# A graph network, LSTM and attention kernel on one core: the attention layer fed from a feature-major sum y

## The chip, the cores and the metric

The kernel runs on one core of one Trainium2 chip. The metric is the device time of one execution, in microseconds (us). Engines are named PE (TensorE), ACT (ScalarE), DVE (VectorE), POOL (GpSimd) and SP (SyncE, which issues the loads and stores here).

## What is computed

`x` is [128 batches, 128 nodes, 128 features] in float32, `adj` is [128, 128]. Cut to what matters:

```python
h = relu(einsum('ts,bsh->bth', adj, x @ Wg0 + bg0))
h = relu(einsum('ts,bsh->bth', adj, h @ Wg1 + bg1))
for p in range(1, 5):                       # windows of p nodes
    last = lstm_last(Wih[p-1], Whh[p-1], ..., windows of h)
    h[:, idx, :] = last                     # idx: last node of each window
x = layernorm(x + h)                        # the first norm
Xq, Xv = x @ W_lin.T, x @ W_val.T           # 4 heads of 32
e = sum(leaky_relu(Xq[:, src] + Xq[:, dst]) * a) + log(adj[src, dst] + 1e-8)
attn = softmax of e over the edges of one source node
Y = segment_sum(attn * Xv[:, dst], by src)
out = layernorm(x + Y @ W_out.T)            # the second norm
```

## The kernel before

The 128 batches are cut into 32 tiles of `BT = 4` batches. The state h lies by feature (features on the partitions, nodes and batches along the row) as a sum of two parts, `hT_hi` and `hT_lo`, which a fast matmul can take. The program has two halves, and each engine runs `first` (`front`) and then `second` (`back`), in program order, held together by semaphores.

**The front.** A pipeline over the 32 tiles makes the two graph layers and the LSTM of windows of one node. Then come the LSTM passes for p = 2, 3 and 4 (`phases[1:]`). The pass for p = 4 is the last. It works on 8 LSTM tiles of 16 batches (4 tiles of `BT` each), two at a time, so in four pairs. A pair has 4 steps t, and each step has one item for each of its two tiles, s = 0 and 1: `from_input` and, for t > 0, `from_state` on PE (L434 to L436, L448 to L452), the gate activations and the tanh on ACT (L540, L528), and on DVE the products and sums of the cell (L765, L768, L775), the product that gives h (L782) and its cut into hi and lo (L753, L755). A pair's first items (t = 0) have no `from_state` and no L765 and L775. `tiles_done` counts finished LSTM tiles.

**The back.** `slot(n)` is one step of a pipeline over the tiles, for n from -3 (`FIRST`) to `tiles + LAG + 2`, with `LAG = 12`. The order on each engine is that in which `slot` is written. A tile k passes these steps:

- POOL adds hi and lo (`sum_halves`, L922). PE turns the sum, so that nodes lie on the partitions (`turn_h`, L981). DVE adds x (`residual`, L1181) and takes the statistics (`stats_in`, L1188). POOL makes 1/std and the shift from them (`factors`, L943 to L961). ACT applies both (`normalize_x1`, L1122). PE turns x1 back (`turn_x1`, L988) and ACT copies it (`x1_turned`, L1148).
- PE projects queries and values (`project`, L996), ACT takes the hi parts (`query_hi` L1109, `value_hi` L1113), DVE the lo parts (`query_lo` L1193, `value_lo` L1198), PE gathers queries by edge (`gather`, L1005 and L1006), ACT does the leaky ReLU (L1144), PE the scores (`edge_scores`, L1015).
- Every 8 tiles DVE runs a softmax in eight steps, in four slots, with the exponential on ACT (L1128). PE turns it (`attention_by_edge`), ACT copies it out (`attention_out`, L1105).
- 12 slots later: `value_gather` (L1040, L1041), `weight_values` (DVE, L1234), `sum_by_source` (L1057), `copy_yT` (L1140), `output` (L1068), `add_mixed` (DVE, L1240), `stats_out` (L1246), `factors` again, and `normalize_out` (two batches on ACT, L1134, two on POOL, L928).

In the first norm's path everything waits for the last of it: `project(n)` needs `x1T`, which needs `normalize_x1(n)`, which ACT does in slot n - 1 behind `value_hi(n - 1)`.

Of the kernel before, what the change touches and what calls it, by code (L numbers as in the profile page):

```python
# [7 lines left out]
F32 = mybir.dt.float32  # L8
# [4 lines left out]
P = 128  # L13
# [12 lines left out]
Part = namedtuple("Part", "S CREDIT phases sync gpsimd tensor scalar vector")  # L26

# [37 lines left out]
class Tables:  # L65


    def __init__(self, sb, HEADS, E):
# [13 lines left out]
        self.minus_half = sb("minus_half", [P, 2, BT])  # L82


def front(nc, sb, sem, tables, hT_hi, hT_lo, ident, adj_sb, psum, x, adj, Wg0, bg0, Wg1, bg1, Wih, Whh, bih, bhh,
# [56 lines left out]
    bias = sb("bias", [P, SKIPS * GATES])  # L142
# [33 lines left out]
             "row_edges onehots wT_psum wT_ready adj_psum adj_done eps_done log_done diag_done log_psum log_ready ends_ready sames shifted caps")  # L176
# [92 lines left out]
    def run_tensor(pe):  # L269
# [150 lines left out]
        for ph in phases[1:]:  # L420
            for it in range(ph.iters):
# [37 lines left out]
    def run_scalar(act):  # L459
# [63 lines left out]
        for ph in phases[1:]:  # L523
            for it in range(ph.iters):
# [31 lines left out]
    def run_vector(dve):  # L556
# [66 lines left out]
        def ends_and_sames():  # L623
# [6 lines left out]
            dve.tensor_tensor(same_b[:, 0:E - 1], sorted_row[:, 0, 1:E], sorted_row[:, 0, 0:E - 1], ALU.is_equal).then_inc(S["sames"], 1)  # L630

# [92 lines left out]
        for n in range(SLOTS):  # L724
# [16 lines left out]
        for ph in phases[1:]:  # L741
            for it in range(ph.iters):
# [15 lines left out]
                for tile, t, k, forgets in ph.body():  # L758
# [3 lines left out]
                    c = cell[s][:, 0:ph.width]  # L762
                    if t > 0:
# [30 lines left out]
def back(nc, sb, sem, tables, before, hT_hi, hT_lo, ident, psum, x, a, src, out):  # L794
# [5 lines left out]
    B = x.shape[0]  # L800
    tiles = B // BT
# [7 lines left out]
    RING = LAG + 6  # L809
    X_RING = 2  # L810
    FIRST, LAST = -3, tiles + LAG + 3
# [6 lines left out]
    x1T = sb("x1T", [P, 2, TW])  # L818
# [11 lines left out]
    rstd = sb("rstd", [P, 2, 2, BT])  # L830
    shift = sb("shift", [P, 2, 2, BT])
# [513 lines left out]
```

## Time and profile before

| | |
|---|---|
| median of 3 runs | 957.97 us (957.38 to 958.12) |
| the profiled execution, its own time | 958.21 us |
| its span, first to last instruction | 956.4 us |
| PE busy | 895.3 us, 94% |
| DVE busy | 691.9 us, 72% |
| ACT busy | 637.8 us, 67% |
| POOL busy | 208.6 us, 22% |
| mean granted TensorE clock | 0.985 |

The profile gives each instruction's engine, line, start and duration. PE's busy share counts the modelled ends of pipelined matmuls, so it overstates how full PE is; the idle time in front of an instruction, and what ended it, say more. Starts are counted from the first instruction. The front lasts until about 634 us, the back from there.

### The profile page before, as it was taken

The page shows a single profiled execution, that of the slowest core. Times are in us where ns is not written, and L with a number is a line of the kernel's source. Part 1 is how long each engine was busy: PE and PEld are TensorE (multiplying, and loading weights), DVE is VectorE, ACT ScalarE, POOL GpSimd, SP SyncE. Part 2 cuts the span into 40 slices and gives each one's busy share as a digit, 9 for nine tenths or more (in the row PEclk, how much of TensorE's full clock was granted, in tenths as well). Part 3 has the DMA queues.
Part 4 walks back from the last instruction along what each step waited for, and adds up shares of the span by engine and source line. Part 5 has one row for each costly group of instructions (what it writes and reads, how often), then busy time and mean ns, then how long its engine had stood idle before and what let it go on. Part 6 is the DMA issues. An engine that isn't in the chain of part 4 may idle for free.

```text
span 956.4 us, 15626 instructions
## 1 busy us (share of the span) xinstructions
PE 895.3 (94%) x5523; PEld 774.2 (81%) x5523; DVE 691.9 (72%) x1365; ACT 637.8 (67%) x1170; POOL 208.6 (22%) x568
## 2 busy tenths in 40 slices
PE   7999999979999999999999999968879999999895
PEld 6898998858777889999987778847757888888684
DVE  5878888877777787777877776754556786776764
ACT  2777887766767766676766566646766677766354
POOL 0000000000000000000001000026655666776665
PEclk9999999999999999999999999988999999999998
DMA  4212111000000000000000000001111122221122
GB/s 108 76 45 67 56 57 51 5 1 22 1 1 1 1 1 1 1 1 1 1 1 0 1 1 1 1 22 34 46 44 35 56 63 61 57 68 34 53 59 67
DMA packets 56701, 28.67 MB, mean 30 GB/s; under 512 B 2705, under 2 KB 56625, under 8 KB 56625
## 3 DMA queue, kind: packets, MB, share of 16 engines
q1 hardware_dynamic: 55248, 27.47, 10.1%
q8 instruction: 45, 0.74, 0.3%
q10 hardware_dynamic: 1376, 0.22, 0.1%
q14 instruction: 32, 0.25, 0.1%
HBM read 19.29 MB, written 8.39 MB: 29 GB/s over the span
## 4 chain that ended last, share of the span: by engine, by line
PE 60%; ACT 7%; DVE 6%; POOL 4%; issue 3%; DVEq 0%; ACTq 0%; POOLq 0%
PE psum L434 8%; PE psum L435 8%; PE psum L436 7%; PE psum L996 6%; PE psum L452 6%; PE psum L448 6%; PE psum L449 6%; PE psum L1057 4%; PE psum L1068 2%; ACT x_kept L1122 2%; PE psum L1040 2%; PE psum L988 2%; POOL rstd L959 1%; PE psum L1015 1%; ACT work L540 1%
## 5 line engine op out<-in xcount | busy, mean ns | idle before, releaser
L540 ACT ACTIVATE work<-psum,bias 128x512 f32<-128x512 f32 (+1 forms) x408 | 234.1, 622 | 30.4 <-PE psum L452 29.8
L922 POOL TENSOR_TENSOR hsum<-hT_hi,hT_lo 128x512 f32<-128x512 f32 x32 | 41.8, 1308 | 519.0 <-DVE hT_lo L755 519.0
L434 PE MATMUL psum<-hT_hi,w_hi 128*128 128x512 f32 (+1 forms) x408 | 147.9, 362 | 2.9 <-ACT work L540 2.2
L435 PE MATMUL psum<-hT_lo,w_hi 128*128 128x512 f32 (+1 forms) x408 | 147.7, 362 | 0.0
L436 PE MATMUL psum<-hT_hi,w_lo 128*128 128x512 f32 (+1 forms) x408 | 146.5, 359 | 0.0
L528 ACT ACTIVATE work<-work 128x512 f32<-128x512 f32 (+1 forms) x112 | 63.8, 570 | 102.7 <-DVE work L775 69.2
L782 DVE TENSOR_TENSOR work<-work 128x512 f32<-128x512 f32 (+1 forms) x112 | 68.5, 612 | 52.0 <-ACT work L528 52.0
L448 PE MATMUL psum<-hs_hi,w_hi 128*128 128x512 f32 (+1 forms) x288 | 103.9, 361 | 2.0 <-DVE hs_hi L753 1.8
L452 PE MATMUL psum<-hs_lo,w_hi 128*128 128x512 f32 (+1 forms) x288 | 104.1, 362 | 0.0
L449 PE MATMUL psum<-hs_hi,w_lo 128*128 128x512 f32 (+1 forms) x288 | 103.1, 358 | 0.0
L434 PEld LDWEIGHTS psum<-hT_hi,w_hi 128*128 128x128 f32 x408 | 76.7, 188 | 17.0 <-ACT work L540 5.4
L436 PEld LDWEIGHTS psum<-hT_hi,w_lo 128*128 128x128 f32 x408 | 76.8, 188 | 10.5
L435 PEld LDWEIGHTS psum<-hT_lo,w_hi 128*128 128x128 f32 x408 | 76.6, 188 | 9.7
L768 DVE TENSOR_TENSOR work<-work 128x512 f32<-128x512 f32 (+1 forms) x112 | 69.3, 619 | 20.8 <-ACT work L540 20.8
L483 ACT ACTIVATE work<-psum,bias 128x512 f32<-128x512 f32 x96 | 64.8, 682 | 15.2 <-PE psum L344 15.0
L996 PE MATMUL psum<-w_qv,x1T 128*128 128x128 f32 x512 | 67.1, 287 | 3.0 <-ACT x1T L1148 3.0
L996 PEld LDWEIGHTS psum<-w_qv,x1T 128*128 128x128 f32 x512 | 62.9, 200 | 5.8 <-ACT x1T L1148 5.7
L1234 DVE TENSOR_TENSOR va<-psum,attn 128x512 f32<-128x512 f32 x64 | 42.8, 683 | 32.2 <-PE psum L1041 32.1
L1057 PE MATMUL psum<-from_node,va 128*128 128x128 f32 x512 | 63.2, 276 | 2.0 <-DVE x_kept L1240 2.0
L1122 ACT ACTIVATE x_kept<-y,shift,rstd 128x128 f32<-128x128 f32 x128 | 52.7, 483 | 16.3 <-POOL shift L961 16.3
L448 PEld LDWEIGHTS psum<-hs_hi,w_hi 128*128 128x128 f32 x288 | 54.1, 188 | 11.3 <-DVE hs_hi L753 4.6
L452 PEld LDWEIGHTS psum<-hs_lo,w_hi 128*128 128x128 f32 x288 | 54.0, 188 | 10.6 <-DVE hs_lo L755 4.1
(186 smaller groups left out, 1947.4 us busy)
## 6 DMA issues: line engine op xcount, KB each, us to landing
work<-x SPq DMA_DIRECT2D x32, 256.0 KB, 2.8
x_res<-x SPq DMA_DIRECT2D x32, 256.0 KB, 2.8
out<-x_kept SPq DMA_DIRECT2D x32, 256.0 KB, 2.3
work<-L_gnn_Wih SPq DMA_DIRECT2D x4, 256.0 KB, 3.0
work<-L_gnn_Whh SPq DMA_DIRECT2D x3, 256.0 KB, 2.9
bg_all<-L_gnn_bg ACTq DMA_DIRECT2D x2, 64.0 KB, 5.2
edge_row_i<-L_gnn_src SPq DMA_DIRECT2D x1, 128.0 KB, 5.6
adj_sb<-adj SPq DMA_DIRECT2D x1, 64.0 KB, 3.0
```

The costliest lines, as they stand in the source:

```text
L434: pe.matmul(out, w_hi[:, w, g, :], xh, start=True, stop=False)
L435: pe.matmul(out, w_hi[:, w, g, :], xl, start=False, stop=False)
L436: mm = pe.matmul(out, w_lo[:, w, g, :], xh, start=False, stop=(t == 0))
L448: pe.matmul(out, w_hi[:, w, g, :], hh, start=False, stop=False)
L449: pe.matmul(out, w_lo[:, w, g, :], hh, start=False, stop=False)
L452: pe.matmul(out, w_hi[:, w, g, :], hl, start=False, stop=True).then_inc(gate_psum[g], 1)
L540: op = act.activation(gate[s][g][:, 0:ph.width], psum[:, 4 * s + g, 0:ph.width], ACT.Tanh if g == G else ACT.Sigmoid, bias=bias[:, b:b + 1])
L768: op = dve.tensor_tensor(i_g, gate[s][I][:, 0:ph.width], gate[s][G][:, 0:ph.width], ALU.mult)
L782: dve.tensor_tensor(h_full[s][:, 0:ph.width], gate[s][O][:, 0:ph.width], tanh_c[s][:, 0:ph.width], ALU.mult).then_inc(S["h_mul"], 1)
L996: mm = pe.matmul(psum[:, bank, b * P:(b + 1) * P], x1T[:, k % 2, b * P:(b + 1) * P], w, start=True, stop=True)
L1057: mm = pe.matmul(psum[:, sum_bank(k), b * P:(b + 1) * P], va[:, k % 2, c, b * P:(b + 1) * P], from_node[:, c, :], start=(c == 0), stop=(c ...
L1122: op = act.activation(x1_kept[:, k % RING, b, :], y[:, k % 2, b, :], ACT.Identity, bias=shift[:, at, 0, b:b + 1], scale=rstd[:, at, 0, b:b ...
```

## The change

1. A new input, `x_by_feature`, holds x with features first, laid out so by the host. SP loads it into a ring of 4 (`x_add`) for all 32 tiles, ahead of the stores.
2. `make_y(k)` on POOL adds hi and lo into `h_sum` and then x, and writes `y_by_feature`. Both lie where `hT_hi` and `hT_lo` lie. Tiles 0 to 23 are made while the last LSTM pass runs, as soon as their states are done; tiles 24 to 31 in slots 0 to 7.
3. The projections read `y_by_feature` directly. The mean is taken out by centring the weights (`centre_back_weights`, four DVE instructions in the front). The 1/std goes onto the query (hi and lo) and onto the attention weights (`edge_rstd`, from two small matmuls and three DVE instructions per group of 8 tiles). `turn_x1`, `x1_turned`, `residual` and `normalize_x1` are gone. PE turns y once (`turn`), ACT copies it out (`read_turned`), DVE takes the statistics from the copy.
4. `query_hi` is done by DVE for the first 12 tiles, by ACT in four pieces after that. `query_lo` and `add_mixed` are four DVE instructions instead of one. `attention_out` moves from ACT to DVE.
5. The turns, statistics and factors of tiles 0 and 1 and the query of tile 0 are done inside the last pair of the LSTM (`entry`), and the back starts at slot 0, not -3.

```diff
+        def make_y(k):
             blocks = last_pass.batches // BT
             pool.wait_ge(FS["tiles_done"], last_pass.tiles_before + k // blocks + 1 + before.CREDIT)
             cols = slice(k * TW, (k + 1) * TW)
-            pool.tensor_tensor(hsum[:, k % 2], hT_hi[:, cols].bitcast(F32), hT_lo[:, cols].bitcast(F32), ALU.add).then_inc(S["hsum_ready"], 1)
+            both = h_sum[:, cols]
+            pool.tensor_tensor(both, hT_hi[:, cols].bitcast(F32), hT_lo[:, cols].bitcast(F32), ALU.add).then_inc(S["h_summed"], 1)
+            pool.wait_ge(x_loaded[k % X_RING], 16 * (k // X_RING + 1))
+            pool.wait_ge(S["h_summed"], k + 1)
+            pool.tensor_tensor(y_by_feature[:, cols].rearrange("p (b t) -> p b t", b=BT), both.rearrange("p (t b) -> p b t", b=BT),
+                               x_add[:, k % X_RING], ALU.add).then_inc(S["y_made"], 1)
...
-        for n in range(FIRST, LAST):
+        tail = (last_pass.batches // BT) * 2
+        for k in range(tiles - tail):
+            make_y(k)
+        factors(-2)
+        factors(-1)
+        for n in range(LAST):
             if has(n - 3 - LAG) and not late(n - 3 - LAG):
                 normalize_out(n, n - 3 - LAG)
-            if has(n + 3):
-                sum_halves(n + 3)
             if has(n + 2) or has(n - 2 - LAG):
                 factors(n)
+            if n < tail:
+                make_y(tiles - tail + n)
...
                 for tile, t, k, forgets in ph.body():
+                    ending = in_last_pair(ph, it, k)
+                    if ending and t == 1:
+                        entry.turned(pe, k % 2)
                     from_input(tile, t, k)
+                    if ending and t == 0:
+                        entry.turn(pe, k % 2)
+                    if is_last(ph, it, k):
+                        pe.wait_ge(S["gates_read"], ph.items_after - 1 + CREDIT)
+                        entry.query(pe)
                     if t > 0:
                         from_state(k, forgets)
...
         def project(k, bank, w, free, made):
-            pe.wait_ge(S["xT_ready"], k + 1)
             if k:
                 pe.wait_ge(free, k)
             for b in range(BT):
-                mm = pe.matmul(psum[:, bank, b * P:(b + 1) * P], x1T[:, k % 2, b * P:(b + 1) * P], w, start=True, stop=True)
+                mm = pe.matmul(psum[:, bank, b * P:(b + 1) * P], y_of(k, b), w, start=True, stop=True)
             mm.then_inc(made, 1)
...
         def query_lo(k):
             dve.wait_ge(S["q_hi"], k + 1)
-            dve.tensor_tensor(xq_lo[:, :, :], by_bank(Q), xq_hi[:, :, :].bitcast(F32), SUB).then_inc(S["xq_ready"], 1)
+            for b in range(BT):
+                op = dve.scalar_tensor_tensor(out=xq_lo[:, b, :], in0=psum[:, Q, b * P:(b + 1) * P], scalar=scale_of(k, b),
+                                              in1=xq_hi[:, b, :].bitcast(F32), op0=ALU.mult, op1=SUB)
+            op.then_inc(S["xq_ready"], 1)
```

POOL, from its last set-up instruction to its first `factors`. Before:

```order
L267 MEMSET first_row 1x3
L922 TENSOR_TENSOR hsum<-hT_hi,hT_lo 128x512 x2
L943 TENSOR_TENSOR diff<-stats 128x4
L944 TENSOR_TENSOR mean_sum<-stats 128x4
L945 TENSOR_TENSOR m_sum<-stats 128x4
```

And of the change (24 pairs of these two additions in all, the first and the last shown):

```order
L278 MEMSET first_row 1x3
L971 TENSOR_TENSOR h_sum<-hT_hi,hT_lo 128x512
L974 TENSOR_TENSOR y_by_feature<-h_sum,x_add 128x512
...
L971 TENSOR_TENSOR h_sum<-hT_hi,hT_lo 128x512
L974 TENSOR_TENSOR y_by_feature<-h_sum,x_add 128x512
```

Where two POOL instructions of this size stood ahead of the first `factors`, 48 stand now.

PE, from the last LSTM item to the projection of tile 1. Before (L449 and L452 are the item's last; L981 and L988 turn, L996 projects, L1005 and L1006 gather):

```order
L449 MATMUL psum<-hs_hi,w_lo 128x512
L452 MATMUL psum<-hs_lo,w_hi 128x512
L981 MATMUL psum<-ident,hsum 128x128 x8
L988 MATMUL psum<-ident,x_kept 128x128 x4
L996 MATMUL psum<-w_qv,x1T 128x128 x8
L981 MATMUL psum<-ident,hsum 128x128 x4
L1005 MATMUL psum<-ends,xq_hi 128x256
L1006 MATMUL psum<-ends,xq_lo 128x256
```

And of the change (L1049 projects, L1042 turns, L1066 and L1067 gather, L1076 scores):

```order
L461 MATMUL psum<-hs_hi,w_lo 128x512
L464 MATMUL psum<-hs_lo,w_hi 128x512
L1049 MATMUL psum<-w_qv,y_by_feature 128x128 x4
L1042 MATMUL psum<-ident,y_by_feature 128x128 x4
L1066 MATMUL psum<-ends,xq_hi 128x256
L1067 MATMUL psum<-ends,xq_lo 128x256
...
L1049 MATMUL psum<-w_qv,y_by_feature 128x128 x8
L1076 MATMUL psum<-leaky,a_wide 32x256 x4
L1042 MATMUL psum<-ident,y_by_feature 128x128 x4
```

The two turns of tiles 0 and 1 and the query of tile 0 have left this place for the last pair, and a slot has one turn instead of two.

## Rows read from the trace of the kernel before

**Rows 1.** Busy time by stage (length, PE, PEld, DVE, ACT, POOL, clock): pair 3, last pass.
```profile
560.50:598.50 38.00, 38.00 (x163) 30.20 (x162) 27.58 (x45) 25.19 (x40) 0.00 (x0) 1.00 0.00 1
```
**Rows 2.** Timeline, DVE and POOL where pair 1 ends (start us, us, instruction).
```profile
520.48 0.69 DVE L755 TENSOR_TENSOR hT_lo<-work,hT_hi 128x512 fp32r<-128x512 f32 x1
...
521.35 3.26 POOL L922 TENSOR_TENSOR hsum<-hT_hi,hT_lo 128x512 f32<-128x512 f32 x2 [519.04 <-DVE hT_lo L755]
521.69 1.77 DVE L768 TENSOR_TENSOR work<-work 128x512 f32<-128x512 f32 x1
523.39 1.50 DVE L753 CAST hT_hi<-work 128x512 fp32r<-128x512 f32 x1
```
**Rows 3.** Timeline, DVE and PE from the end of pair 2 to that of pair 3.
```profile
559.82 0.69 DVE L755 TENSOR_TENSOR hT_lo<-work,hT_hi 128x512 fp32r<-128x512 f32 x1
...
572.10 0.43 DVE L753 CAST hs_hi<-work 128x512 fp32r<-128x512 f32 x1
...
576.30 0.40 PE L448 MATMUL psum<-hs_hi,w_hi 128*128 128x512 f32 x1
...
597.90 0.69 DVE L755 TENSOR_TENSOR hT_lo<-work,hT_hi 128x512 fp32r<-128x512 f32 x1
```
**Rows 4.** Groups by line (count, busy us, mean ns, idle before).
```profile
L922 POOL TENSOR_TENSOR hsum<-hT_hi,hT_lo 128x512 f32<-128x512 f32 x32 | 41.8, 1308 | 519.0 <-DVE hT_lo L755 519.0
L493 ACT ACTIVATE hT_hi<-psum 128x512 fp32r<-128x512 f32 x32 | 35.0, 1095 | 0.3 <-PE psum L397 0.3
L507 ACT ACTIVATE hT_hi<-psum 128x512 fp32r<-128x512 f32 x32 | 19.2, 599 | 9.0 <-PE psum L380 9.0
L948 POOL TENSOR_SCALAR minus_mean<-mean_sum 128x4 f32<-128x4 f32 (+1 forms) x48 | 10.8, 225 | 0.0
L605 DVE TENSOR_SCALAR_CACHE_REDUCE count_i<-key_row,key_col 128x256 f32<-128x256 f32 x2 | 1.0, 477 | 0.0
```
**Rows 5.** Timeline, PE and DVE from the LSTM's end to tile 1's gather.
```profile
633.26 0.39 PE L452 MATMUL psum<-hs_lo,w_hi 128*128 128x512 f32 x1
...
637.38 0.69 DVE L755 TENSOR_TENSOR hT_lo<-work,hT_hi 128x512 fp32r<-128x512 f32 x1
638.71 0.87 DVE L1188 BATCH_NORM_STATS2 stats<-y 128x6 f32<-128x128 f32 x4
656.98 0.37 PE L1005 MATMUL psum<-ends,xq_hi 128*128 128x256 f32 x1
```
**Rows 6.** Timeline, POOL: one `factors` of an entering tile and the `hsum` behind it.
```profile
653.23 0.20 POOL L943 TENSOR_TENSOR diff<-stats 128x4 f32<-128x4 f32 x1 [4.70 <-DVE stats L1188]
...
656.41 1.29 POOL L922 TENSOR_TENSOR hsum<-hT_hi,hT_lo 128x512 f32<-128x512 f32 x1
```
**Rows 7.** Timeline, ACT: `query_hi` of tiles 1, 9 and 12 (one each slot).
```profile
655.11 0.60 ACT L1109 ACTIVATE xq_hi<-psum 128x512 fp32r<-128x512 f32 x1 [0.76 <-PE psum L996]
...
700.72 0.60 ACT L1109 ACTIVATE xq_hi<-psum 128x512 fp32r<-128x512 f32 x1 [0.76 <-PE psum L996]
...
725.82 0.60 ACT L1109 ACTIVATE xq_hi<-psum 128x512 fp32r<-128x512 f32 x1 [0.51 <-PE psum L996]
```
**Rows 8.** Timeline, PE: one full slot, from projection to projection.
```profile
763.58 1.95 PE L996 MATMUL psum<-w_qv,x1T 128*128 128x128 f32 x16
...
769.98 0.61 PE L988 MATMUL psum<-ident,x_kept 128*128 128x128 f32 x4
770.35 0.37 PE L1005 MATMUL psum<-ends,xq_hi 128*128 128x256 f32 x1
...
771.79 1.95 PE L996 MATMUL psum<-w_qv,x1T 128*128 128x128 f32 x16
```
**Rows 9.** Timeline, DVE: two softmax scans of one size.
```profile
698.95 0.67 DVE L1208 TENSOR_TENSOR_SCAN row_a<-cap_f,rows 128x256 f32<-128x256 f32 x1
...
702.85 1.58 DVE L1211 TENSOR_TENSOR_SCAN row_b<-cap_b,row_a 128x256 f32<-128x256 f32 x1
```
**Rows 10.** Timeline, PE after an idle stretch in slot 10.
```profile
714.10 1.11 PE L988 MATMUL psum<-ident,x_kept 128*128 128x128 f32 x4 [3.92 <-DVE y L1181]
```

More of the change, by code:

```diff
@@ L26 @@
 Part = namedtuple("Part", "S CREDIT phases sync gpsimd tensor scalar vector")
+Entry = namedtuple("Entry", "turn turned query read stats scale_query")
 class LstmPhase:
@@ L534, in run_scalar @@
                     s = k % 2
+                    if in_last_pair(ph, it, k) and t == 0:
+                        entry.read(act, s)
                     for g in ((I, G, O) if t == 0 else (F, I, G, O)):
@@ L791, in front, with back @@
     return Part(S, CREDIT, phases, run_sync, run_gpsimd, run_tensor, run_scalar, run_vector)
-def back(nc, sb, sem, tables, before, hT_hi, hT_lo, ident, psum, x, a, src, out):
-    B = x.shape[0]
-    tiles = B // BT
+def back(nc, sb, sem, tables, before, hT_hi, hT_lo, y_by_feature, h_sum, ident, psum, xt, a, src, out):
+    tiles = xt.shape[0]
     TW = BT * P
@@ L1083, in slot @@
             if has(n + 2):
-                turn_h(n + 2)
+                turn(n + 2)
             if has(n):
@@ L1144, in leaky_relu @@
             act.activation(leaky[:, h], psum[:, Z + h, :].rearrange("p (b e) -> p b e", b=2), ACT.Prelu, alpha=SLOPE).then_inc(S["leaky_ready"], 1)
[L1146 to L1148 removed]
         def slot(n):
[L1151 to L1152 removed]
             if has(n):
[L1154 removed]
+                if not scaled_by_vector(n):
+                    query_hi(n)
                 value_hi(n)
[L1156 to L1157 removed]
             g, quarter = softmax_at(n)
@@ L1249, in slot @@
         def slot(n):
+            if n > 0 and n % GT == LAG % GT and has(n - LAG):
+                attention_out((n - LAG) // GT)
             if has(n - 2 - LAG):
@@ L1296, in program @@
         with ExitStack() as room:
-            second = back(nc, lambda name, shape, dt=F32: room.enter_context(nc.sbuf_tensor(name, shape, dt)), sem, tables, first,
-                          hT_hi, hT_lo, ident, psum, x, a, src, out)
+            second, entry = back(nc, lambda name, shape, dt=F32: room.enter_context(nc.sbuf_tensor(name, shape, dt)), sem, tables, first,
+                          hT_hi, hT_lo, y_by_feature, h_sum, ident, psum, xt, a, src, out)
             block = ctx.enter_context(nc.Block())
@@ L1304, in _ @@
                 second.sync(sp)
+            @block.tensor
+            def _(pe):
+                first.tensor(pe, entry)
+                second.tensor(pe)
+            @block.scalar
+            def _(act):
+                first.scalar(act, entry)
+                second.scalar(act)
+            @block.vector
+            def _(dve):
+                first.vector(dve, entry)
+                second.vector(dve)
             @block.gpsimd
```

306 lines of the change are left out of this document (177 added, 129 removed).

## The prediction

> **What bounds the kernel now.** I read the busy time by stage first, then the timelines at the seams. In the last LSTM pass PE is full: in pair 3 it is busy for all of 38.0 us, while DVE works 27.6 us and POOL nothing [rows 1]. The back has three regimes. At its entry PE stands: its last LSTM matmul starts at 633.26, DVE ends the states at 638.07, and the gather of tile 1 comes only at 656.98 [rows 5]. From there to tile 9 a slot takes 5.7 us, (700.72 - 655.11) / 8 [rows 7], by the loop of the first norm (value_hi, normalize_x1, turn, copy, project). Later a slot takes 8.2 us, 771.79 - 763.58, and PE has no gap in it [rows 8]. So work taken from PE counts there, and at the entry and in the early slots the length of the chain.
>
> **The new load on POOL.** The part I look at hardest is make_y. Tiles 0 to 23 are 48 POOL instructions of 128x512, and they come as three bursts of 16, at the starts of pairs 2, 3 and 4. Before, only two of that size ran there, and the trace shows what they did: DVE's L768 took 1.77 us and its cast L753 1.50 us [rows 2], where the same took 0.69 and 0.43 [rows 2, 3]. So each POOL instruction held a DVE instruction up by 1.08 us, and the second got its turn although DVE's cast was ready: the two engines took turns. In the back one of two scans of a size took 1.58 us, the other 0.67 [rows 9], an excess of nearly the same size. Pair 2 took 39.34 us (559.82 - 520.48) and pair 3, without POOL, 38.08 (597.90 - 559.82) [rows 2, 3]: two POOL instructions made the pass 1.26 us longer.
>
> The Trainium skill has the rule for this (SBUF — State Buffer, Who interferes with whom): a DVE instruction with two SBUF inputs contends with a GpSimd instruction that reads SBUF, and the one that comes second blocks fully. The trace agrees, with 1.08 us each. Every DVE product and sum of the cell has two inputs in SBUF, so by this rule all of them are open to it; a change that judged POOL's time as free would be wrong.
>
> **The sum, part by part.** Against the profiled execution's own 958.21 us:
>
> 1. *The bursts.* After the end of pair 2 DVE does 16 instructions from 560.51 to 572.53, 12.0 us [rows 3]. Taking turns with POOL, each costs its own time (five of 0.69 and one of 0.43 in an item, 0.65 on average) and one delay. The first addition of a tile is L922's, delay 1.08. The second reads h_sum at a step of four numbers, and no row shows POOL doing that. From below it costs the same 1.08. From above, ACT's L493, which writes with that step, took 1095 ns where L507 took 599 [rows 4]; 1308 ns times that ratio is 2.39 us, a delay of 2.16. I take 1.25, near the lower end, since L922 is the row of the same engine and only one of three operands is strided. So 8 x (1.73 + 1.90) = 29.0 us in place of 12.0, 17.0 late. Behind the burst there is slack: the cast of 572.10 ends at 572.53 and its matmul starts at 576.30 [rows 3], 3.8 us. Each burst then costs 13.2 us, three 39.7. With 1.08 for both it would be 8 x 3.46 - 12.0 - 3.8 = 11.9, or 35.7; at the measured 0.63 an instruction, 48 x 0.63 = 30.2; with 2.16, 8 x 4.54 - 15.8 = 20.5, or 61.5. The two sums of before are gone: -1.3.
> 2. *Work moved into pair 4.* Two copies on ACT (0.6 each, as L507 [rows 4]), two sets of statistics on DVE (0.87 each [rows 5]) and the query's four matmuls on PE (0.9, half of L996's 1.8 between its start and the next line's [rows 8]), in a pair whose slack the burst has used: +3.9. Nothing hides it; the scaling of the query lies beside from_state.
> 3. *The front.* Four small DVE instructions with a wait of PE behind them; L605 is the nearest, 0.48 us for twice the width [rows 4]. +1.0, at most 2.
> 4. *The entry.* In the new order tile 0 needs nothing more after the LSTM. DVE ends the states at 638.07, cuts value_lo(0) (0.6, a DVE instruction's pace), takes statistics of tile 2 (0.8), scales and cuts query 1 (0.7 + 0.9): gather(1) at about 641.2 against 656.98 [rows 5]. -15.8.
> 5. *Slots 1 to 12.* The norm's loop is gone. Late next is POOL: a factors took 3.18 us, 656.41 - 653.23 [rows 6]; three small instructions of it go, each like L948 with 0.225 [rows 4], so 2.5 stay; behind it stands a make_y in slots 0 to 7, 1.29 + 1.46 + 0.1. A slot is then 5.35 us: the query of tile 3 at 639.5 + 2.5 + 2.85 + 2.5 = 647.4, that of tile 9 at 679.5. Before it was 700.72 [rows 7], so 21.2 in all, 5.4 of them new. From tile 9 to 12 it took 25.1 us [rows 7]; I put 18.5, since normalize_x1 and the turn that waited for it leave these slots but the softmax chain stays: -6.5. Together -11.9. DVE's query_hi (0.7 for 12 tiles) lies in time that residual leaves and in DVE's idle.
> 6. *Slots 12 to 31.* PE loses one turn of four matmuls, 0.37 us from 769.98 to 770.35 [rows 8]. 19 x 0.37 = -7.0. ACT's and DVE's pieces (query_hi in four; query_lo and add_mixed in four, +0.2 each by 0.87 for four pieces [rows 5] against 0.69 for one whole [rows 3]) come in place of normalize_x1, x1_turned and residual, and neither engine fills its slot; their cover is the 8.2 us of PE.
> 7. *The end.* From tile 31 to the end PE no longer covers DVE: add_mixed +0.2 in some of its slots, and attention_out's three DVE instructions: +2.0, between 0 and 3.
>
> SP: 32 loads now go out ahead of all stores, but the last needs y_made of slot 4 while the first store comes in slot 15; POOL has no queue of its own. Nothing waits.
>
> Sum: 39.7 - 1.3 + 3.9 + 1.0 - 15.8 - 11.9 - 7.0 + 2.0 = +10.6, so 968.8, and the median of the runs stands 0.2 below the profiled execution: **968.6 us**. About 0.2% is what a measurement of this kernel can tell from no change.
>
> A second page bears on the open price. The Trainium skill (GPSIMD Engine Reference, Performance pitfalls for Q7 kernels) gives about 2.9 cycles an element instead of 1.9 for reads stepping over more than 8 bytes, half as much again. As an estimate by that page the second addition would take 1.9 us, each burst some 3 us more, the whole 978. No run here shows it yet.
>
> **The rivals.**
>
> *Linear (chance 0.15).* A long burst costs no more for each instruction than the two did, 0.63 us, since DVE has 10.4 us idle in a pair [rows 1]. Then 30.2 in place of 39.7: 959.1. Against it: the two fell on one wait for the tanh, and a burst of 16 outlasts the slack.
>
> *POOL yields, faster (0.18).* make_y has two waits in each tile, and if DVE uses them to go first, POOL runs mostly in DVE's idle 10.4 us a pair. 16 instructions hold the port for 17.3 us (1.08 each); 6.9 us are left over, 3.8 are slack, 3.1 a burst, 9.3 in all: 968.6 - 39.7 + 9.3 = 938.2. It decides for faster from about 9 us a burst downwards. Against it stand the alternation in rows 2; for it, that only two instructions are seen there, back to back and without a wait between.
>
> *The clock and the stride (0.17).* PE, held back in a burst, stands some 3 to 5 us in each item. After 3.92 us idle the trace shows its next four matmuls in 1.11 us [rows 10] where they took 0.61 [rows 8], the 1.2 GHz level of the clock in place of 2.4. If this comes on top, each burst is followed by some us at half speed, 3 x 3; with the upper price of the stride (61.5) the sum reaches 990 to 999.
>
> The forecast itself has 0.50, over 961 to 980. That the change doesn't do what it says (POOL finishing a burst so late that turn and query wait) needs 39 us for a burst of 29, and is in the third rival.
>
> **How the numbers follow.** The likeliest time is the forecast's. The range must leave out no more than 2 in 10: it gives up most of the faster rival and the far end of the third, and goes from 950 to 992. Faster by over 0.2% is the second rival and the part of the linear one in which the gains are some 5 us larger than summed: 0.18 + 0.06 = 0.24. Within 0.2%: 0.05, from the linear one. Slower: 0.71.
>
> **What the profile should show.** In pairs 2 to 4 DVE's cell instructions of 1.7 us and more while POOL's two additions run, POOL bursts near 29 us, and pairs of about 51 us instead of 38. The strided addition's own mean, against 1.29. After the LSTM's last matmul the gather of tile 1 about 8 us later, not 24. Slots of 5.3 us until tile 9, bounded by POOL, and 7.85 us later. I am wrong if the pairs stay under 44 us, or if the back does not become some 33 us shorter.

## The result, and the profile after

The changed kernel takes 973.92 us (median of 4 runs, 973.46 to 974.41), the kernel before in the same comparison 957.67 us (956.97 to 958.12). The ratio is 1.017, with a 95% interval from 1.0156 to 1.0185: slower by 16.3 us, where 968.6 had been forecast. The profiled execution took 973.46 us, its span is 971.6 us and its mean granted clock 0.976, against 956.4 and 0.985 before.

The page of the changed kernel: the busy line, and the strips of DVE, POOL and the granted clock in 40 slices of 24.3 us.

```profile
PE 891.9 (92%) x5411; PEld 766.5 (79%) x5411; DVE 752.2 (77%) x1555; ACT 587.5 (60%) x1086; POOL 264.5 (27%) x552
...
DVE  5888888877878777777778878698767797887774
POOL 0000000000000000000004628093795455556655
PEclk9999999999999999999999897979999999999998
```

ACT has lost 50 us of work and PE 3, DVE has gained 60 and POOL 56. The POOL strip shows the new bursts in slices 22 to 28, and the clock falls under 0.9 in three of the same slices (23, 25 and 27).

The same stretch by pairs: busy time by stage of the changed kernel (length, PE, PEld, DVE, ACT, POOL, clock, DMA share, GB/s), from one pair's first finished tile to the next. PEld is PE's loading of weights. These are pairs 2, 3 and 4, and they answer to [rows 1].

```profile
522.42:574.82 52.40, 42.98 (x163) 33.17 (x162) 44.04 (x45) 23.27 (x38) 26.80 (x16) 0.90 0.15 40
574.82:628.29 53.47, 43.92 (x163) 33.58 (x162) 43.27 (x44) 23.59 (x38) 26.79 (x16) 0.87 0.15 40
628.29:680.78 52.49, 43.80 (x189) 34.28 (x188) 45.24 (x57) 24.28 (x41) 33.70 (x30) 0.90 0.14 40
```

Pair 3 took 38 us and PE was busy for all of it. Now a pair takes 52 to 53, PE stands for 9 of them, and DVE is busy for 43 to 45 instead of 27.6, in pairs 2 and 3 with no more instructions than in [rows 1] (45 and 44). The same instructions last longer.

Timeline of DVE and POOL in the changed kernel, at the start of the first burst. It answers to [rows 2]; L807, L787 and L789 are the lines L768, L753 and L755 of before.

```profile
522.42 0.69 DVE L789 TENSOR_TENSOR hT_lo<-work,hT_hi 128x512 fp32r<-128x512 f32 x1
523.03 0.69 DVE L821 TENSOR_TENSOR work<-work 128x512 f32<-128x512 f32 x1
523.29 1.58 POOL L971 TENSOR_TENSOR h_sum<-hT_hi,hT_lo 128x512 f32<-128x512 f32 x1 [520.99 <-DVE hT_lo L789]
523.63 1.78 DVE L807 TENSOR_TENSOR work<-work 128x512 f32<-128x512 f32 x1
525.01 1.82 POOL L974 TENSOR_TENSOR y_by_feature<-h_sum,x_add 128x512 f32<-128x512 f32 x1
525.34 1.78 DVE L787 CAST hT_hi<-work 128x512 fp32r<-128x512 f32 x1
526.79 1.46 POOL L971 TENSOR_TENSOR h_sum<-hT_hi,hT_lo 128x512 f32<-128x512 f32 x1
```

Each DVE instruction waits out one of POOL's, then POOL waits out one of DVE's, and so on: L807 lasts 1.78 us, L787 1.78 instead of 0.42. The burst ends at 551.24, 28.0 us after its start, with this instruction of POOL's own timeline:

```profile
549.73 1.51 POOL L974 TENSOR_TENSOR y_by_feature<-h_sum,x_add 128x512 f32<-128x512 f32 x1
```

The seams of the back, PE's timeline in the changed kernel: the entry (answers to [rows 5]), a slot of tiles 1 to 12 (to [rows 7]), a full slot (to [rows 8]) and the last projection.

```profile
686.47 0.56 PE L1066 MATMUL psum<-ends,xq_hi 128*128 128x256 f32 x1
...
706.82 1.95 PE L1049 MATMUL psum<-w_qv,y_by_feature 128*128 128x128 f32 x16
...
712.27 1.95 PE L1049 MATMUL psum<-w_qv,y_by_feature 128*128 128x128 f32 x16
...
780.01 1.95 PE L1049 MATMUL psum<-w_qv,y_by_feature 128*128 128x128 f32 x16
...
787.74 1.50 PE L1049 MATMUL psum<-w_qv,y_by_feature 128*128 128x128 f32 x12
...
891.63 1.61 PE L1049 MATMUL psum<-w_qv,y_by_feature 128*128 128x128 f32 x13
```

The states end at 683.27 and the gather of tile 1 follows 3.2 us later; before it came 18.9 us later [rows 5]. A slot of the early tiles takes 5.45 us, a full one 7.73. The early one is POOL's, as its timeline shows, which has no gap between `make_y` (L971, L974) and `factors` (seven instructions, the last L1008):

```profile
703.79 1.26 POOL L971 TENSOR_TENSOR h_sum<-hT_hi,hT_lo 128x512 f32<-128x512 f32 x1
705.20 1.52 POOL L974 TENSOR_TENSOR y_by_feature<-h_sum,x_add 128x512 f32<-128x512 f32 x1
706.68 0.20 POOL L994 TENSOR_TENSOR diff<-stats 128x4 f32<-128x4 f32 x1
...
708.25 1.04 POOL L1008 TENSOR_TENSOR rstd<-var_eps,minus_half 128x4 f32<-128x4 f32 x1
709.26 1.27 POOL L971 TENSOR_TENSOR h_sum<-hT_hi,hT_lo 128x512 f32<-128x512 f32 x1
```

Cut at the same events, the 15.2 us between the two spans go like this (us; starts from the two traces; "to here" is after minus before):

| event | before | after | to here | this stage | forecast |
|---|---|---|---|---|---|
| first tile of pair 1 done | 520.48 | 522.42 | +1.9 | +1.9 | +1.0 |
| first tile of pair 4 done | 635.59 | 680.78 | +45.2 | +43.3 | +42.3 |
| gather of tile 1 | 656.98 | 686.47 | +29.5 | -15.7 | -15.8 |
| projection of tile 12 | 724.73 | 742.28 | +17.6 | -11.9 | -11.9 |
| projection of tile 31 | 880.56 | 891.63 | +11.1 | -6.5 | -7.0 |
| end of the span | 956.4 | 971.6 | +15.2 | +4.1 | +2.0 |

### The profile page after: what moved, and what is told of

It reads as the page before. It is cut to its first block, busy times and chain, and to the rows that moved or that the text cites. A ratio compares the mean times of both kernels' runs of the same rounds, so it can differ in the third digit from the quotient of the medians.

```text
span 971.6 us, 15384 instructions
## 1 busy us (share of the span) xinstructions
PE 891.9 (92%) x5411; PEld 766.5 (79%) x5411; DVE 752.2 (77%) x1555; ACT 587.5 (60%) x1086; POOL 264.5 (27%) x552
## 4 chain that ended last, share of the span: by engine, by line
PE 52%; DVE 15%; POOL 6%; issue 4%; ACT 4%; ACTq 0%; DVEq 0%; POOLq 0%
PE psum L446 7%; PE psum L448 6%; PE psum L447 6%; PE psum L464 5%; PE psum L460 5%; PE psum L461 5%; PE psum L1122 4%; PE psum L1049 4%; DVE work L807 2%; PE psum L1133 2%; DVE work L821 2%; PE psum L1105 2%; POOL rstd L1008 1%; ACT work L562 1%; DVE hs_hi L787 1%
## 5 line engine op out<-in xcount | busy, mean ns | idle before, releaser
L562 ACT ACTIVATE work<-psum,bias 128x512 f32<-128x512 f32 (+1 forms) x408 | 231.6, 621 | 23.9 <-PE psum L464 23.3
L971 POOL TENSOR_TENSOR h_sum<-hT_hi,hT_lo 128x512 f32<-128x512 f32 x32 | 50.4, 1574 | 570.9 <-DVE hT_lo L789 570.9
L460 PE MATMUL psum<-hs_hi,w_hi 128*128 128x512 f32 (+1 forms) x288 | 108.7, 377 | 23.4 <-DVE hs_hi L787 23.2
L821 DVE TENSOR_TENSOR work<-work 128x512 f32<-128x512 f32 (+1 forms) x112 | 76.2, 681 | 53.7 <-ACT work L548 53.7
L464 PE MATMUL psum<-hs_lo,w_hi 128*128 128x512 f32 (+1 forms) x288 | 109.2, 379 | 4.6 <-DVE hs_lo L789 4.6
L461 PE MATMUL psum<-hs_hi,w_lo 128*128 128x512 f32 (+1 forms) x288 | 107.2, 372 | 0.0
L446 PEld LDWEIGHTS psum<-hT_hi,w_hi 128*128 128x128 f32 x408 | 77.5, 190 | 17.6 <-ACT work L562 5.4
L807 DVE TENSOR_TENSOR work<-work 128x512 f32<-128x512 f32 (+1 forms) x112 | 78.6, 702 | 15.8 <-ACT work L562 15.8
L448 PEld LDWEIGHTS psum<-hT_hi,w_lo 128*128 128x128 f32 x408 | 77.1, 189 | 10.9
L447 PEld LDWEIGHTS psum<-hT_lo,w_hi 128*128 128x128 f32 x408 | 77.3, 190 | 10.2
L1049 PE MATMUL psum<-w_qv,y_by_feature 128*128 128x128 f32 x512 | 64.0, 278 | 1.9 <-DVE hT_lo L1277 1.9
L1122 PEld LDWEIGHTS psum<-from_node,va 128*128 128x128 f32 x512 | 59.7, 192 | 5.3 <-issue 3.7
L1049 PEld LDWEIGHTS psum<-w_qv,y_by_feature 128*128 128x128 f32 x512 | 61.0, 194 | 2.2 <-DVE hT_lo L1277 2.1
L461 PEld LDWEIGHTS psum<-hs_hi,w_lo 128*128 128x128 f32 x288 | 56.6, 197 | 7.2
```

Of the source, the lines that this page charges most:

```text
L446: pe.matmul(out, w_hi[:, w, g, :], xh, start=True, stop=False)
L447: pe.matmul(out, w_hi[:, w, g, :], xl, start=False, stop=False)
L448: mm = pe.matmul(out, w_lo[:, w, g, :], xh, start=False, stop=(t == 0))
L460: pe.matmul(out, w_hi[:, w, g, :], hh, start=False, stop=False)
L461: pe.matmul(out, w_lo[:, w, g, :], hh, start=False, stop=False)
L464: pe.matmul(out, w_hi[:, w, g, :], hl, start=False, stop=True).then_inc(gate_psum[g], 1)
```

## Experiments

Theory A, the forecast's: a POOL addition of 128x512 that reads SBUF and a DVE instruction take turns, so what counts is how many turns lie on DVE's chain between two items. Its rivals: the pass is longer for another reason in the change (linear cost, POOL's writes, the added DMA or waits, the work moved into pair 4). Except where said, an edit is against the changed kernel. A "pair" is the time from one pair's first finished tile to the next, for pairs 2, 3 and 4. A "quiet pair" is pair 3 of the kernel before, 38.08 us.

### The additions alone, in the kernel before

```diff
+        for k in range(24):
+            pool.wait_ge(FS["tiles_done"], ...)
...
+            pool.tensor_tensor(hsum[:, 0], hT_hi[:, cols].bitcast(F32), hT_lo[:, cols].bitcast(F32), ALU.add).then_inc(S["idle_a"], 1)
+            pool.wait_ge(S["idle_a"], k + 1)
+            pool.tensor_tensor(hsum[:, 1, :].rearrange("p (b t) -> p b t", b=BT), hsum[:, 0, :].rearrange("p (t b) -> p b t", b=BT),
+                               hT_hi[:, cols].bitcast(F32).rearrange("p (b t) -> p b t", b=BT), ALU.add).then_inc(S["idle_b"], 1)
...
         for n in range(FIRST, LAST):
```

> The kernel before, with 48 idle additions on POOL at the places of the change's bursts (24 of two contiguous inputs, 24 with one strided input; their results are not used). Theory A (POOL and DVE take turns at SBUF, a burst of 16 costs the pass 14 to 15 us): 957.7 + 3 x 14.3 = about 1000 us, pairs 2 to 4 of the last pass at 52 to 54 us. Theory B (the longer pass of the change comes from the work and the waits that it puts into the last pair, and from the front): 958 to 965 us.

Measured: 1002.28 us, ratio 1.0467 (1.0452 to 1.0483). The pairs take 53.33, 52.46 and 53.37 us. Its groups on POOL (count, busy, mean ns; the number behind them is idle time before):

```profile
L972 POOL TENSOR_TENSOR hsum<-hsum,hT_hi 128x512 f32<-128x512 f32 x24 | 42.5, 1772 | 1.9
L922 POOL TENSOR_TENSOR hsum<-hT_hi,hT_lo 128x512 f32<-128x512 f32 x32 | 41.8, 1306 | 0.1
L970 POOL TENSOR_TENSOR hsum<-hT_hi,hT_lo 128x512 f32<-128x512 f32 x24 | 36.5, 1520 | 572.1 <-DVE hT_lo L755 568.7 <-POOL hsum L972 0.5
```

Nothing else of the change is in this kernel: no loads of x, no turns or query in pair 4, no other weights. The pass grows by 44.1 us (679.84 - 520.68 against 115.1), the change's by 43.3. The additions alone make the pass what it is. L970 does what L922 does and takes 1520 ns against 1306, since it takes turns with DVE.

### The same writes without the reads

```diff
+            if k < 24:
...
+                pool.memset(both, 0.5).then_inc(S["h_summed"], 1)
...
+                pool.memset(y_by_feature[:, cols], 0.5).then_inc(S["y_made"], 1)
+                return
```

Each addition of tiles 0 to 23 is replaced by three fills of what it wrote, the last of which signals in its place.

> The changed kernel with the 48 additions of tiles 0 to 23 replaced by fills, three for each addition, so that POOL is busy and writes the same places but reads nothing; y of these tiles is left out (a constant stands there). Theory A in the form 'a POOL instruction that reads SBUF holds DVE up': the bursts cost nothing, 973.9 less some 40 = 930 to 937 us. Rival (any POOL instruction, or a busy POOL as such, holds DVE up): bursts of three fills for an addition cost about as much as before, 960 to 975 us.

Measured: 933.23 us, ratio 0.975 (0.9735 to 0.9764). Pairs of 37.97, 39.22 and 40.81 us. DVE and POOL at the start of the second burst:

```profile
559.97 1.11 POOL L975 MEMSET h_sum<- 128x512 f32 x2 [9.23 <-DVE hT_lo L789]
560.54 0.81 DVE L787 CAST hT_hi<-work 128x512 fp32r<-128x512 f32 x1
561.13 0.69 POOL L977 MEMSET h_sum<- 128x512 f32 x1
561.39 0.69 DVE L789 TENSOR_TENSOR hT_lo<-work,hT_hi 128x512 fp32r<-128x512 f32 x1
561.94 1.11 POOL L981 MEMSET y_by_feature<- 128x512 f32 x2
562.00 0.68 DVE L807 TENSOR_TENSOR work<-work 128x512 f32<-128x512 f32 x1
```

POOL is as busy here as in the change's bursts, in the same place and behind the same semaphores, with the same loads of x. L789 and L807, with two inputs in SBUF, keep their 0.69 and 0.68 us; the cast takes 0.81 instead of 0.42. So it is the additions' reads that hold the two-input instructions, and not POOL's being busy, the waits, the DMA or the writes. The writes hold only the cast, and the pass pays little for that: pair 2 is as long as a quiet pair, pair 3 1.1 us longer. The pass takes 118.0 us (639.25 - 521.25); of the change's 158.4 the additions therefore make 40.4, or 0.84 us for each of 48, with what the clock adds (the next run). Pair 4 is 3.1 us longer than before's 37.7: that is the moved work.

### The second addition without its step

```diff
-                               ... both.rearrange("p (t b) -> p b t", b=BT),
+                               ... both.rearrange("p (b t) -> p b t", b=BT),
```

> The changed kernel with h_sum read contiguously in the second addition (the order of y within a tile is then left wrong, the amount of work the same). Theory A: the time that a POOL instruction holds the port is what counts; 1.53 us falls to 1.26, so 24 x 0.27 = 6.5 us less in the bursts and 8 x 0.27 = 2.2 us in the slots that POOL bounds: 965.2 us. Rival (each POOL instruction costs a fixed delay, whatever its length): only the 2.2 us in the slots, 971.7 us.

Measured: 961.29 us, ratio 1.0044 (1.0027 to 1.0061). Pairs of 48.66, 48.66 and 50.45 us, a burst of 25.8. The second addition's group in this kernel, and under it the window behind the burst, as in the stages' view above:

```profile
L974 POOL TENSOR_TENSOR y_by_feature<-h_sum,x_add 128x512 f32<-128x512 f32 x32 | 44.7, 1397 | 4.6
...
552.00:556.00 4.00, 4.00 (x19) 3.19 (x18) 3.68 (x6) 2.43 (x5) 0.00 (x0) 1.00 0.00 0
```

And in the changed kernel, the group and the same window, with one inside the burst:

```profile
L974 POOL TENSOR_TENSOR y_by_feature<-h_sum,x_add 128x512 f32<-128x512 f32 x32 | 53.0, 1655 | 4.6
...
532.00:536.00 4.00, 3.03 (x6) 2.01 (x7) 3.79 (x3) 0.15 (x1) 3.86 (x3) 0.50 0.33 96
...
552.00:556.00 4.00, 4.00 (x11) 3.15 (x12) 3.13 (x6) 2.17 (x4) 0.00 (x0) 0.57 0.23 66
```

With nobody to take turns with, L974 takes 1.53 us with the step (1.52 in the slot shown above) and 1.27 without. That is 0.26 an instruction, 2.1 a burst, and the burst is 28.0 - 25.8 = 2.2 shorter. But the pass is 10.6 us shorter (147.8 against 158.4), which is more than either theory gave: 3.7 us in pair 2, 4.8 in pair 3 and 2.0 in pair 4. The two windows show the rest: behind the burst PE gets 11 matmuls into 4 us in the change and 19 here. PE's timeline in the change shows what came before:

```profile
532.17 0.80 PE L460 MATMUL psum<-hs_hi,w_hi 128*128 128x512 f32 x1 [4.67 <-DVE hs_hi L787]
...
549.92 0.50 PE L460 MATMUL psum<-hs_hi,w_hi 128*128 128x512 f32 x1 [2.76 <-DVE hs_hi L787]
...
551.85 0.50 PE L464 MATMUL psum<-hs_lo,w_hi 128*128 128x512 f32 x1 [1.19 <-DVE hs_lo L789]
...
552.95 0.63 PE L464 MATMUL psum<-hs_lo,w_hi 128*128 128x512 f32 x1
```

PE stands for 2.76 and 1.19 us at the burst's end, and the granted clock falls from 1.00 to 0.57, most of the stretch at the 1.2 GHz level; matmuls of 0.40 us become 0.63. In the kernel without the step PE stands for 1.25 and 0.94 there, and the clock stays at 1.00:

```profile
547.83 0.50 PE L460 MATMUL psum<-hs_hi,w_hi 128*128 128x512 f32 x1 [1.25 <-DVE hs_hi L787]
...
549.50 0.50 PE L464 MATMUL psum<-hs_lo,w_hi 128*128 128x512 f32 x1 [0.94 <-DVE hs_lo L789]
```

The first drop, after 4.67 us, lies inside the burst, where DVE is late and PE waits for it anyway; the one behind the burst has no such cover. At 0.57 for 4 us it costs some 1.7 us, an estimate from the window. Behind the changed kernel's second and third bursts the stages read:

```profile
604.00:608.00 4.00, 3.88 (x9) 3.11 (x10) 3.13 (x7) 1.90 (x4) 0.00 (x0) 0.50 0.20 66
...
657.00:661.00 4.00, 3.23 (x13) 2.37 (x14) 3.83 (x10) 1.23 (x3) 3.61 (x8) 1.00 0.21 66
```

In pair 3 PE had stood for 3.24 and 1.19 us and the low level lasts some 6 us, about 3.1 us lost by the same estimate. In pair 4 it had stood for 1.64 us and nothing is lost. Without the step the clock is at 1.00 behind all three bursts. So the step's own 2.1 us a burst and the clock's 1.7, 3.1 and 0 add up to 3.8, 5.2 and 2.1, near the 3.7, 4.8 and 2.0 by which the pairs are shorter. The first experiment's kernel loses more this way, about 3.0, 1.6 and 3.0 us, and its 44.1 is dearer than the 40.4 above in part for that.

### Fewer in the pass: 16 tiles in the slots

```diff
-        tail = (last_pass.batches // BT) * 2
+        tail = (last_pass.batches // BT) * 4
```

> The changed kernel with tiles 16 to 31 made in slots 0 to 15 and only 0 to 15 in the pass: the burst of pair 4 goes. Theory A: 14 us less in pair 4, and POOL has room in slots 8 to 15 (2.5 us of factors in slots of 6 to 7.7 us): 959 to 962 us. Rival (the last pair is long by the moved turns, statistics and query, or POOL then bounds slots 8 to 15): 966 to 973 us.

Measured: 963.43 us, ratio 1.0064 (1.0049 to 1.0079). That lies between the two expected ranges, 1.4 us above theory A's. The third burst is gone and pair 4 takes 40.69 us instead of 52.49; 11.8 us less, where 14 were expected. The back, from there to the end of the span, is 2.8 longer, 293.6 against 290.8, with a `make_y` now in slots 8 to 15 too. So a burst's 16 additions cost 11.8 in the pass and 2.8 in the slots.

### Out of the burst, into DVE's waits

```diff
+        def gated():
+            plan = []
+            for pair, items in ((1, (0, ..., 6)), (2, (0, ..., 6)), (3, (1, ..., 5))):
...
+                    if t > 0:
+                        gates.append(("fc_done", nf))
+                    gates.append(("c_ready", n + 1))
+                plan += gates[:{1: 12, 2: 12, 3: 8}[pair]]
+            return plan
...
+            if gates:
+                pool.wait_ge(FS[gates[0][0]], gates[0][1])
...
+            if gates:
+                pool.wait_ge(FS[gates[1][0]], gates[1][1])
-        tail = (last_pass.batches // BT) * 2
+        tail = (last_pass.batches // BT) * 4
```

The first wait stands ahead of the first addition, the second ahead of the second. `fc_done` and `c_ready` are semaphores that DVE's cell raises: the first with L804, behind which it may have to wait for ACT's gates, the second when the cell state is done, behind which it waits for ACT's tanh.

> Tiles 16 to 31 in slots 0 to 15, and the 32 additions of tiles 0 to 15 spread over pairs 2 to 4 (12, 12 and 8), each held back until DVE has finished L804 or L814, behind which DVE stands 0.7 us waiting for ACT. Theory A (an addition costs what it overlaps of DVE's ready work): each delays DVE by about 0.5 us and not 1.1, 12 x 0.5 less 3.8 of slack = some 2 us a pair; from the 963.4 of the kernel with 16 tiles in the slots two bursts of 14.3 go and some 6 us come: 941 us, faster than the kernel before. Rival (what counts is the number of additions in the pass, wherever they start): 32 x 0.9 = 29 us stay, 963 us.

Measured: 945.92 us, ratio 0.9879 (0.9864 to 0.9893). Pairs of 42.90, 43.46 and 42.53 us. 32 additions are in the pass, as in the run above, yet it is 17.5 us faster, and 4.9 above the 941 of theory A. The granted clock is 1.00 in all three pairs; in the kernel above the low level behind its two bursts costs about 4.7 us by the estimate of before, so the rest of the gain, near 13 us, is not the clock's. The pass takes 128.9 us; over the 118.0 of the kernel without reads that is 10.9 for 32, or 0.34 us each instead of 0.84.

### The end: one addition instead of four pieces

```diff
+            if late(m):
+                dve.tensor_tensor(x1_kept[:, m % RING], by_bank(out_bank(m)), x1_kept[:, m % RING], ALU.add).then_inc(S["o_read"], 1)
+                return
```

> The changed kernel with add_mixed of the last 11 tiles as one sum again, in which the scale by 1/std is left out. From the last projection to the end the change took 4.1 us more than before. If that is add_mixed in four pieces (1.10 us and not 0.69): 11 x 0.41 = 4.5 us at most, 970 us. If it is attention_out on DVE and the small matmuls in front of it: unchanged, 973.9 us.

Measured: 970.95 us, ratio 1.0146 (1.0124 to 1.0167). From the projection of tile 31 to the end it takes 77.4 us, the change 80.0 and the kernel before 75.8. In the change four pieces of `add_mixed` take 1.12 us:

```profile
958.15 1.12 DVE L1335 SCALAR_TENSOR_TENSOR x_kept<-x_kept,rstd,psum 128x128 f32<-128x128 f32 x4 [1.30 <-PE psum L1133]
```

In this kernel one instruction of 128x512 does it in 0.69. 2.6 of the end's 4.1 us are these pieces, read from one trace of each; the intervals of the two ratios overlap, so the whole times alone would not prove it. The other 1.5 us were not taken apart.

### The step moved from POOL to PE

x is laid by node and then batch, both additions are contiguous, and PE reads y with the step of four.

```diff
-            pool.tensor_tensor(y_by_feature[:, cols].rearrange("p (b t) -> p b t", b=BT), both.rearrange("p (t b) -> p b t", b=BT),
-                               x_add[:, k % X_RING], ALU.add)
+            pool.tensor_tensor(y_by_feature[:, cols], both, x_add[:, k % X_RING].rearrange("p b t -> p (b t)"), ALU.add)
...
-        return y_by_feature[:, k * TW + b * P:k * TW + (b + 1) * P]
+        return y_by_feature[:, k * TW:(k + 1) * TW].rearrange("p (t b) -> p b t", b=BT)[:, b, :]
...
```

> The changed kernel with x laid by node and then batch by the host, as h lies, so that the second addition is contiguous and PE reads y at a step of four in the turns and as the weights of the projections. As the kernel with the contiguous addition, if PE reads weights at that step for nothing: 961 to 962 us. If a strided weight load costs as POOL's strided read does (a fifth more on 0.19 us, 8 loads of 2 passes in 32 slots): 966 us or more.

Measured: 1008.03 us, ratio 1.0529 (1.0511 to 1.0547), far from the 961 to 962 of the one and far above the 966 from which the other began. The pass is within 1 us that of the run without the step (148.6 against 147.8). The loss is in the back. The projection's weight loads in this kernel, by group, and in the changed kernel (second fence):

```profile
L1049 PEld LDWEIGHTS psum<-w_qv,y_by_feature 128*128 128x128 f32 x512 | 122.1, 328 | 0.3 <-DVE hT_lo L1277 0.3
```
```profile
L1049 PEld LDWEIGHTS psum<-w_qv,y_by_feature 128*128 128x128 f32 x512 | 61.0, 194 | 2.2 <-DVE hT_lo L1277 2.1
```

y is the operand that is loaded as weights. Read at a step of four numbers, a load takes 328 ns instead of 194, two thirds more where a fifth was reckoned, and the matmuls wait for it: a tile's projection takes 3.7 us instead of 1.8, and a full slot 9.7 instead of 7.7.

```profile
785.45 3.89 PE L1049 MATMUL psum<-w_qv,y_by_feature 128*128 128x128 f32 x16
789.17 1.95 PE L1122 MATMUL psum<-from_node,va 128*128 128x128 f32 x16
```

### All three together

This kernel joins the gated additions, the layout and a scale of the late tiles on ACT, so that `add_mixed` is one addition there.

```diff
+        def scale_y(m):
+            for b in range(BT):
+                op = act.activation(x1_kept[:, m % RING, b, :], x1_kept[:, m % RING, b, :], ACT.Copy, scale=scale_of(m, b))
+            op.then_inc(S["y_scaled"], 1)
...
                 copy_yT(n - 1 - LAG)
+                if late(n - 1 - LAG):
+                    scale_y(n - 1 - LAG)
```

> The gated placement, the layout that makes the second addition contiguous, and the late tiles' scale by 1/std done by ACT, idle there, so that add_mixed is one sum again. From the gated kernel (941 expected) some 2 us less in the slots that POOL bounds, 2 to 3 in the pass, 3 at the end: 934 us. Rival: as the gated kernel, since PE bounds what these touch: 940 us.

Measured: 981.38 us, ratio 1.025 (1.0234 to 1.0265). It loses for the same reason: its loads of y take 328 ns too. Its pass takes 124.7 us, 4.2 less than that of the gated kernel with the step.

### Gated additions and the scale on ACT, with the old layout

The gates, `scale_y` and `tail` of the last run stay, the layout is again the change's. With them, in `add_mixed`:

```diff
+            if late(m):
+                dve.wait_ge(S["y_scaled"], m - first_late + 1)
+                dve.tensor_tensor(x1_kept[:, m % RING], by_bank(out_bank(m)), x1_kept[:, m % RING], ALU.add).then_inc(S["o_read"], 1)
+                return
```

> The gated placement with the late tiles' scale done by ACT and add_mixed of these as one sum, y laid as in the change. The kernel with the sum in one piece gave 2.9 us; if it was add_mixed's length alone and ACT has the room: 945.9 - 2.9 = 943 us. Rival (ACT's four pieces come into the chain of copy_yT and normalize_out): 946 us or more.

Measured: 943.22 us (942.97 to 944.36), the kernel before beside it 958.13; ratio 0.9852 (0.9836 to 0.9869). The two gated kernels' passes end within 0.1 us of each other (650.55 and 650.60), and the back behind is 3.0 us shorter here, which agrees with the sum in one piece. This version leaves nothing out and beats both kernels, by 14.9 us and by some 31. DVE and POOL in the first and in a later item of its pair 3, then that pair by stage:

```profile
567.83 1.29 POOL L990 TENSOR_TENSOR h_sum<-hT_hi,hT_lo 128x512 f32<-128x512 f32 x1 [6.15 <-DVE work L807]
568.39 1.28 DVE L821 TENSOR_TENSOR work<-work 128x512 f32<-128x512 f32 x1 [0.70 <-ACT work L548]
...
575.67 1.60 POOL L990 TENSOR_TENSOR h_sum<-hT_hi,hT_lo 128x512 f32<-128x512 f32 x1 [2.48 <-DVE work L804]
576.23 1.59 DVE L814 TENSOR_TENSOR work<-work 128x512 f32<-128x512 f32 x1
...
577.99 1.56 POOL L995 TENSOR_TENSOR y_by_feature<-h_sum,x_add 128x512 f32<-128x512 f32 x1 [0.72 <-DVE work L814]
578.52 1.58 DVE L821 TENSOR_TENSOR work<-work 128x512 f32<-128x512 f32 x1 [0.70 <-ACT work L548]
```
```profile
564.56:608.02 43.46, 40.60 (x168) 30.47 (x167) 37.40 (x45) 23.49 (x41) 18.43 (x12) 1.00 0.14 37
```

In the first item POOL starts when DVE begins to wait for ACT's tanh. 0.56 us of the addition lie in that wait and L821 is held by 0.6; the next instructions have their own times. In the later one, as in most, each addition holds one instruction by 0.9, L814 and then L821. PE stands for 2.9 us in the pair instead of 9.5, and its clock is 1.00 where the change had 0.87.

So the waits hide less of an addition than the expectation of the first gated kernel had it, which was 0.5 us of hold for each. Over the pair DVE is busy for 37.40 us against 27.66 in the quiet pair, 9.7 us more for 12 additions, or 0.81 each; in the change's pair 3 it was 15.6 for 16, or 0.98. What differs more is that DVE's idle time now takes up some of it: that falls from 10.4 us in the quiet pair to 6.1, and stays at 10.2 in the change. The gates did two things at once: they started the additions at DVE's waits, and they spread them over the pair, two to an item. No run here spreads them without DVE's semaphores, so which of the two brought the gain is open.

### The same additions in other items

```diff
-            for pair, items in ((1, (0, 1, 2, 3, 4, 5, 6)), (2, (0, 1, 2, 3, 4, 5, 6)), (3, (1, 2, 3, 4, 5))):
+            for pair, items in ((1, (2, 3, 4, 5, 6, 7)), (2, (2, 3, 4, 5, 6, 7)), (3, (2, 3, 4, 5))):
```

> As the one before, but a pair's first two items, in which DVE and ACT are the chain and PE waits, are kept free of additions: 12, 12 and 8 of them in items 2 to 7. Theory A (an addition costs the less, the more slack the item has): pairs 2 and 3 go from 43 us to 41, 939 us. Rival (each costs the same in every item): 943 us.

Measured: 944.15 us, ratio 0.9859 (0.9844 to 0.9874), no faster than the version above. The pairs take 41.91, 44.05 and 43.78 us for 42.91, 43.45 and 42.55. My refinement, that the items at a pair's start are the tight ones, fell. The traces show one thing that works against it: an addition now lies on the pair's last item, and the instruction that finishes a pair's first tile (L789) takes 1.89 and 1.90 us at the start of pairs 3 and 4, where it took 0.69. Whether that is all was not taken further.

## Why the prediction was right, and where it was off

The direction and the mechanism held, and the time came out 5.3 us above the forecast, inside its likeliest case (961 to 980). By its steps:

1. **The bursts.** The turns are there, instruction by instruction, and the whole burst takes 28.0 us where 29.0 were worked out. The delay of 1.25 us for the strided addition was right to some tenths: its step costs 0.26 us, near the lower bound as argued. The page that I set against it, the Trainium skill (GPSIMD Engine Reference, Performance pitfalls for Q7 kernels), has half as much again for such a step, which I had made into an estimate of 1.9 us for that addition and 978 for the whole. The trace shows 1.53 us undisturbed, a fifth more than 1.27, so here the measurement decides against the half as much again. The total of the pass was right, +43.3 for +42.3, but made of other parts, and that they nearly cancel is luck. A burst of 28.0 leaves 28.0 - 12.0 - 3.8 = 12.2, not 13.2. The clock, which I had put wholly into a rival, adds about 1.7 us behind the first burst, which makes 13.9 of pair 2's 14.3 over a quiet pair. Behind the second it adds about 3.1 (0.50 in the window from 604 to 608), which makes 15.3 of pair 3's 15.4. Behind the third it adds nothing, and pair 4, less its moved work of 3.1, is 11.7 longer than before. Added up, 3 x 12.2 + 4.8 - 1.3 + 3.1 = 43.2.
2. **Moved work.** +3.1 by the run with fills, for +3.9; the kernel with 16 tiles in the slots, which has no additions in pair 4, gives +3.0.
3. **The front.** +1.9 for +1.0, at the upper end that was named. Other kernels with the same front came to the same event between 521.25 and 522.26, so a part of it is scatter of one execution.
4. **Entry and slots.** Entry -15.7 for -15.8, slots 1 to 12 -11.9 for -11.9, slots 12 to 31 -6.5 for -7.0. POOL was named as next late and is: 5.45 us a slot for 5.35. The 18.5 us for tiles 9 to 12 had been put and not worked out (and 25.1 - 18.5 is 6.6, not 6.5); the projections of the two lie 19.0 us apart, so there the exact agreement is in part luck.
5. **The end** is the term that was mis-sized: +4.1 for +2.0, above the 3 that I gave as its bound. I had costed a sum in four pieces by the statistics' four pieces, 0.87 us. Those have one input, in SBUF; `add_mixed` has two, one of them in PSUM, is another operation, and takes 1.12. Which of these makes it dearer no run takes apart. At the end PE no longer covers it, and its run shows 2.6 of the 4.1. With this the back became 30.0 us shorter where some 33 were forecast.

The rivals: the linear one (959) fell with the first run, since each of 48 additions cost 0.92 us and not 0.63 (44.1 / 48). POOL yields, faster, fell too: with its two waits in each tile POOL still took every second turn. What that rival said of the price is nevertheless reached once the additions are placed by semaphores: an addition then costs 0.34 us, the pass holds 32 of them for 10.9 us in all, 3.6 a pair and so well under the 9 us a burst from which that rival was to decide, and the kernel is faster than before. Of the third rival the clock's half came partly true, 4.8 us in place of 9, and the upper price of the stride did not.

The Trainium skill (SBUF — State Buffer, Who interferes with whom) names a DVE instruction with two SBUF inputs against a GpSimd instruction that reads SBUF. The pair of runs with additions and with fills agrees: 1.78 us against 0.68 for the same L807. The sentence does not cover all that the prediction laid on it. The second instruction that was held in [rows 2] is a cast, which has one input; casts are held by the additions as much (1.78 us in the burst), and the fills stretch them as well (0.81).

## What to carry to other kernels

POOL's free time next to a busy DVE is not free: price each POOL instruction that reads SBUF as one turn of nearly its full length on DVE's chain (1.1 of 1.3 us here), count how many turns fall between two things that PE waits for, and add the clock that PE loses by standing. The same instructions are cheaper when they are spread over DVE's chain and each is started by one of its semaphores (here two an item, at or near its waits for ACT); that took the same 32 additions from 963.4 us to 945.9, from 0.6% slower than the kernel before to 1.2% faster. Whether the spreading or the waits do it is not shown. Before a strided access is moved from one engine to another, look at what it becomes there: as the operand loaded as weights it was dearer than on POOL.

## What the hardware showed that was not expected

- Loading weights for PE at a step of four float32 numbers takes 328 ns instead of 194 and makes a projection twice as long (3.7 us against 1.8).
- A step of four on one of three operands of a POOL addition costs 0.26 us of 1.27, and nothing like the 599 to 1095 ns of ACT's strided write [rows 4].
- POOL's fills, which only write, leave DVE's two-input instructions at 0.68 to 0.69 us, but stretch its cast, which has one input, from 0.42 to 0.81.
- The granted clock fell to its low level after PE had stood for 2.76 and 1.19 us with two matmuls between, and not after 1.25 and 0.94. So a small lengthening of the waits cost more than itself: 1.7 us behind the first burst and 3.1 behind the second, by estimate, and nothing behind the third, where PE had stood for 1.64 and the clock stayed at 1.00.
